# Expert blocks with stationary weights, and weighted rows placed by lower and higher expert

## The diff under test

- w0, with b0 and b1 as four columns beside it, is fetched from HBM for each block into one of six buffers. w1 is resident, and ScalarE copies the block's expert into one of four buffers. Both are the stationary operands of plain float32 products, so the hidden values come out transposed; the biases are per-partition operands of ScalarE's Silu and of VectorE's one fused add and multiply. The split into high and low parts, b1's product, and the transposes of the activation are gone.
- Each block has buffers of its own (`xb`, `yb`).
- The choice weight (by tanh of half the difference of the two logits, times half the gate) is carried in the scattered row, and the block's result is multiplied by it. The rows of `y_rows` are placed by whether the token's expert is the lower or the higher of its two, with a token's sequences side by side.
- The lower half is read back once all blocks of experts 0 to 6 have landed, the higher half once all real blocks have; idle blocks are waited for at the very end. The wait values come from the table.
- The two largest logits and their experts are found with VectorE's max and max_index.

```diff
-OPENERS = 130
+OPENERS = 125
+AHEAD = 12
+NW = 6
+NC = 4
+NS = 8
+PARTS = 4
...
@@ sync
+            sp.wait_ge(s_ends, 1)
+            landed_least = [[None] * NS, [None] * NS]
+            for part in range(2):
+                for b in range(0, NS, 4):
+                    at = part * NS + b
+                    landed_least[part][b:b + 4] = least_16(f"landed_{at}", four(ends_i[0:1, at:at + 4], mybir.EngineType.SP, 16 * NBLK))
+            for j in range(NW):
+                load_weights(j)
             sp.wait_ge(s_padw, 16 * (E + 1))
             sp.wait_ge(s_scat, 16 * 2 * B)
+            for j in range(AHEAD):
+                load_block(j)
             for j in range(NBLK):
-                if j >= NX:
-                    sp.wait_ge(s_sc2[j % NX], 16 * (j // NX))
-                load_block(j)
+                stage(load_block, j + AHEAD)
+                stage(load_weights, j + NW)
...
+            wait_landed(0)
+            sp.dma_start(yin[:, 0, :, :], yv[:, 0, :, :]).then_inc(s_yin[PARTS], 16)
+            wait_landed(1)
+            for c in range(PARTS):
+                b0, b1 = c * B // PARTS, (c + 1) * B // PARTS
+                sp.dma_start(yin[:, 1, b0:b1, :], yv[:, 1, b0:b1, :]).then_inc(s_yin[c], 16)
...
@@ scalar
             def F5(j):
+                for h in range(2):
+                    act.wait_ge(s_f4, 2 * j + h + 1)
+                    act.activation(sl[:, j % 3, h * 128:h * 128 + 128], h_bank(j, h)[:, 128:256],
+                                   ACT.Silu, bias=wb[:, j % NW, H + 2 + h:H + 3 + h]).then_inc(s_f5, 1)
...
+            for k in range(-3, NBLK):
+                stage(F2, k + 3)
                 stage(F5, k + 1)
-                stage(F2, k + 3)
+                stage(copy_w1, k + 4 if k >= -1 else -1)
...
@@ vector
+            def F6(j):
+                for h in range(2):
+                    dve.wait_ge(s_f5, 2 * j + h + 1)
+                    dve.scalar_tensor_tensor(aT[:, j % 3, h * 128:h * 128 + 128],
+                                             h_bank(j, h)[:, 0:128],
+                                             wb[:, j % NW, H + h:H + h + 1],
+                                             sl[:, j % 3, h * 128:h * 128 + 128], ALU.add, ALU.mult).then_inc(s_f6, 1)
...
+            def F10b(j):
+                dve.wait_ge(s_yr, j + 1)
+                dve.tensor_scalar(yb[:, j, :], yr[:, j % 2, :], xb[:, j, D + 1:D + 2], None,
+                                  ALU.mult).then_inc(s_f10, 1)
+
+            for k in range(0, NBLK + 2):
+                stage(load_expert, k - 1)
+                stage(F10a, k - 2)
+                stage(F6, k)
+                stage(F10b, k - 2)
...
@@ tensor
             def F4(j):
+                pe.wait_ge(s_w1b, j + 1)
+                pe.wait_ge(s_wb[j % NW], 16 * (j // NW + 1))
+                pe.wait_ge(s_f2, j + 1)
+                if j >= 2:
+                    pe.wait_ge(s_f6, 2 * j - 2)
+                for h in range(2):
+                    for n in (1, 0):
+                        w = (wb[:, j % NW, h * 128:h * 128 + 128], w1_b[:, j % NC, h * 128:h * 128 + 128])[n]
+                        ins = pe.matmul(h_bank(j, h)[:, n * 128:n * 128 + 128], w, xT[:, j % 2, :], start=True, stop=True)
+                    ins.then_inc(s_f4, 1)
...
                 stage(F4, k + 1)
                 stage(F9, k - 1)
                 stage(F1, k + 3)
-                stage(load_expert, k + 2)
-                stage(F7, k)
+                stage(load_expert, k)
```

More of the change, by code:

```diff
@@ L103, in flamingo_kernel @@
         bq_rep = sb("bq_rep", [128, 2, D])
-        vec = sb("vec", [128, 8])
-        g1b, g2b, u2, k1s, k2s, bth, tgx, tgf = (vec[:, i:i + 1] for i in range(8))
+        vec = sb("vec", [128, 10])
+        g1b, g2b, u2, k1s, k2s, bth, tgx, tgf, half_p = (vec[:, i:i + 1] for i in range(9))
         lt16 = sb("lt16", [128, 128], BF16)
@@ L157, in flamingo_kernel @@
         bcum = sb("bcum", [E, 1])
+        bcum_row = sb("bcum_row", [1, E])
         cmp = sb("cmp", [E, NBLK])
@@ L162, in flamingo_kernel @@
         r_i = sb("r_i", [1, NTAB], I32)
[L163 to L168, removed]
+        ends = sb("ends", [1, 2, NS])
+        ends_n = sb("ends_n", [1, 2, NS], I32)
+        ends_i = sb("ends_i", [1, 2 * NS], I32)
+        yin = sb("yin", [128, 2, B, D])
+        wb = sb("wb", [128, NW, WROW])
+        w1_f = sb("w1_f", [128, E, H])
+        w1_b = sb("w1_b", [128, NC, H])
         w2_f = sb("w2_f", [128, E, 2, D])
-        b0_B = sb("b0_B", [128, E, H])
         b2_B = sb("b2_B", [128, E, D])
[L172 to L185, removed]
+        xb = sb("xb", [128, NBLK, ROW])
+        xT = sb("xT", [128, 2, 128])
+        sl = sb("sl", [128, 3, H])
+        aT = sb("aT", [128, 3, H])
+        yr = sb("yr", [128, 2, D])
+        yb = sb("yb", [128, NBLK, D])
         bank = [stack.enter_context(nc.psum_tensor(f"bank{i}", [128, 512], F32)) for i in range(8)]
-        s_pack, s_cst, s_dest, s_pad, s_w2, s_b0, s_b1, s_b2 = (
-            sem("in_" + n) for n in "pack cst dest pad w2 b0 b1 b2".split())
-        s_w01 = [sem(f"in_w01_{h}") for h in range(2)]
+        s_pack, s_cst, s_dest, s_pad, s_w1, s_w2, s_b2 = (
+            sem("in_" + n) for n in "pack cst dest pad w1 w2 b2".split())
+        s_w1b = sem("block_w1_copied")
         s_x = [sem(f"in_x{q}") for q in range(NQ)]
@@ L224, in flamingo_kernel @@
         s_padz = sem("pads_zero")
[L225 to L235, removed]
+        s_xb = [sem(f"block_in{b}") for b in range(NBLK)]
+        s_wb = [sem(f"block_weights{b}") for b in range(NW)]
+        s_f1, s_f2, s_f4, s_f5, s_f6, s_f9, s_f10 = (
+            sem(n) for n in "blk_xT blk_xT_in_sbuf blk_h blk_silu blk_act blk_y blk_y_weighted".split())
+        s_yr = sem("blk_y_biased")
+        s_land = [sem(f"block_landed{b}") for b in range(NS)]
+        s_ends = sem("ends_ready")
+        s_yin = [sem(f"y_in{c}") for c in range(PARTS + 1)]
+        s_fin, s_out = sem("final_rows"), sem("stored")
+        s_gap, s_lean, s_wts = sem("logit_gaps"), sem("gap_tanh"), sem("choice_weights")
         s_v = sem("vector_step")
@@ L298, in _, with least_16, load_weights @@
             sp.wait_ge(s_table, 1)
-            first_row = four(r_i[0:1, 0:4], mybir.EngineType.SP, XS_ROWS - L)
+            expert = [None] * NTAB
+            def least_16(name, values):
+                held = [sp.alloc_register(f"{name}_{i}") for i in range(len(values))]
+                for r, v in zip(held, values):
+                    sp.reg_alu(r, v, 16, ALU.max)
+                return held
+            def load_weights(j):
+                if j % 4 == 0:
+                    expert[j:j + 4] = four(e_i[0:1, j:j + 4], mybir.EngineType.SP, E - 1)
+                if j >= NW:
+                    sp.wait_ge(s_f6, 2 * (j - NW + 1))
+                sp.dma_start(wb[:, j % NW, :], w0[bass.ds(expert[j], 1), :, :].rearrange("a p n -> p (a n)")
+                             ).then_inc(s_wb[j % NW], 16)
@@ new lines, in load_block @@
+            def load_block(j):
+                if j % 4 == 0:
+                    first_row[j:j + 4] = four(r_i[0:1, j:j + 4], mybir.EngineType.SP, XS_ROWS - L)
+                sp.dma_start(xb[:, j, :], xs[bass.ds(first_row[j], L), :]).then_inc(s_xb[j], 16)
+            first_row = [None] * NTAB
+            sp.wait_ge(s_ends, 1)
[4 more added lines that the diff above has]
+                    landed_least[part][b:b + 4] = least_16(f"landed_{at}", four(ends_i[0:1, at:at + 4], mybir.EngineType.SP, 16 * NBLK))
@@ L313, in _, with wait_landed @@
[L313 to L318, removed]
+                stage(load_block, j + AHEAD)
+                stage(load_weights, j + NW)
+            def wait_landed(part):
+                for b in range(NS):
+                    sp.wait_ge(s_land[b], landed_least[part][b])
@@ L319, in _ @@
+            wait_landed(0)
[4 more added lines that the diff above has]
+                sp.dma_start(yin[:, 1, b0:b1, :], yv[:, 1, b0:b1, :]).then_inc(s_yin[c], 16)
+            for c in range(PARTS):
+                b0, b1 = c * B // PARTS, (c + 1) * B // PARTS
                 sp.wait_ge(s_fin, c + 1)
-                sp.dma_start(ov[:, first:end, :], x_res[:, first:end, :]).then_inc(s_out, 16)
@@ L321, in _ @@
-            sp.wait_ge(s_out, 16 * len(CHUNKS))
+                sp.dma_start(ov[:, b0:b1, :], x_res[:, b0:b1, :]).then_inc(s_out, 16)
+            for b in range(NS):
+                sp.wait_ge(s_land[b], 16 * len(range(b, NBLK, NS)))
+            sp.wait_ge(s_out, 16 * PARTS)
         @block.gpsimd
@@ L379, in _ @@
                 step(scatter_row(1, 1), i - 8)
-            def scatter(j, b):
+            for j in range(NBLK):
+                if j >= NS:
+                    pool.wait_ge(s_land[j % NS], 16 * (j // NS))
                 pool.wait_ge(s_f10, j + 1)
                 pool.indirect_dma_start(
[L383 to L387, removed]
```

(139 more changed lines are left out.)

190 lines of the change are left out of this document (45 added, 145 removed).

## The computation

```python
logits = xt @ gate_w.T + gate_b                      # xt: 2048 x 128, layer-normed
top_v, top_i = jax.lax.top_k(logits, 2)              # 8 experts
h0 = jnp.einsum('td,ehd->eth', xt, w0) + b0[:, None, :]   # 256 wide
h1 = jnp.einsum('td,ehd->eth', xt, w1) + b1[:, None, :]
act = h0 * jax.nn.silu(h1)
out_all = jnp.einsum('eth,edh->etd', act, w2) + b2[:, None, :]
...
w = jax.nn.softmax(top_v, axis=-1)[:, :, None]
out = (w * sel).sum(axis=1)                          # sel: the two chosen experts' rows
...
x = x + jnp.tanh(g_ffn[0]) * out
```

## Baseline

| what | value |
|---|---|
| time, median of 3 runs (lowest to highest) | 187.31 us (186.98 to 190.13) |
| profiled execution: its time, its span | 185.78 us, 184.0 us |
| PE busy | 140.7 us, 77% |
| DVE busy | 124.5 us, 68% |
| ACT busy | 93.9 us, 51% |
| POOL busy | 85.7 us, 47% |
| chain that ended last | PE 48%, DMA 13%, issue 12%, POOL 11%, DVE 8% |
| stage of the blocks, first transpose to start of last scatter | 97.05 to 166.88 us |

### Its profile

The page is one execution under the profiler, slowest core; times in us unless marked ns, Lnnn a source line. Parts: engine busy times, 40 slices in busy tenths (PEclk is TensorE's granted clock), DMA queues, the critical chain, the costliest instruction groups (busy, mean ns, idle before and its releaser), DMA issues.

```text
span 184.0 us, 3735 instructions
## 1 busy us (share of the span) xinstructions
PE 140.7 (77%) x1033; PEld 119.7 (65%) x1033; DVE 124.5 (68%) x555; ACT 93.9 (51%) x303; POOL 85.7 (47%) x105
## 2 busy tenths in 40 slices
PE   0787899999998788331897999999899899971000
PEld 0766899999998767221894777777677677750000
DVE  0474556999899989867873777577577767750374
ACT  3333368777866743328203566556556556640470
POOL 8421100311767887887720256645545645663000
PEclk9999699999999999955599999999999999999555
DMA  5999950000011011111514022323223232211896
GB/s 175 272 298 424 386 151 2 0 0 4 31 44 48 31 59 46 46 44 59 162 51 103 14 71 80 88 78 84 74 77 84 62 102 70 62 44 43 247 266 173
DMA packets 21802, 19.11 MB, mean 104 GB/s; under 512 B 3286, under 2 KB 19750, under 8 KB 21270
## 3 DMA queue, kind: packets, MB, share of 16 engines
q1 hardware_dynamic: 18358, 13.61, 24.9%
q0 software_dynamic: 2272, 4.72, 7.6%
q10 hardware_dynamic: 1152, 0.54, 1.1%
HBM read 12.06 MB, written 6.78 MB: 102 GB/s over the span
## 4 chain that ended last, share of the span: by engine, by line
PE 48%; DMA 13%; issue 12%; POOL 11%; DVE 8%; ACT 3%; SPq 2%; ACTq 1%; DVEq 0%; POOLq 0%
POOL xs_lists L357 7%; PE bank L1117 6%; PE bank L1072 5%; PE bank L1099 4%; PE bank L1100 4%; DMA xb<-xs_lists 4%; PE bank L1101 4%; PE bank L1110 4%; DMA y_rows<-yb,xb 4%; POOL rstd L340 3%; DMA pad_i<-in_pads 3%; DMA yin<-y_rows 3%; PE bank L1087 2%; PE bank L1103 2%; SPq L317 2%
## 5 line engine op out<-in xcount | busy, mean ns | idle before, releaser
L382 POOL DMA_INDIRECT y_rows<-yb,xb x39 | 37.3, 957 | 37.5 <-DVE yb L865 37.5
L357 POOL DMA_INDIRECT xs_lists<-rows,pos x32 | 31.8, 992 | 14.3 <-issue 12.0
L853 DVE TENSOR_TENSOR hb<-bank,b_B 128x256 f32<-128x256 f32 x39 | 16.5, 424 | 20.7 <-ACT sl L517 20.7
L1117 PE MATMUL bank<-w_f,aT 128*128 x156 | 24.0, 276 | 1.1 <-ACT aT L521 1.1
L340 POOL TENSOR_TENSOR rstd<-var,halfn 128x2 f32<-128x2 f32 x16 | 11.5, 720 | 27.9 <-DVE var L575 27.7
L517 ACT ACTIVATE sl<-bank 128x256 f32<-128x256 f32 x39 | 14.9, 383 | 18.2 <-PE bank L1103 18.2
L1117 PEld LDWEIGHTS bank<-w_f,aT 128*128 128x128 f32 x156 | 20.6, 192 | 1.6 <-issue 1.6
L1099 PE MATMUL bank<-w_h,xh 128*128 x39 | 18.7, 480 | 0.6 <-DVE xl L846 0.6
L513 ACT ACTIVATE xh<-bank 128x128 fp32r<-128x128 f32 x39 | 10.8, 277 | 13.9 <-PE bank L1087 13.9
L521 ACT ACTIVATE aT<-bank 128x256 f32<-128x256 f32 x39 | 15.0, 385 | 2.5 <-PE bank L1110 2.5
L858 DVE TENSOR_TENSOR ab<-hb,sl 128x256 f32<-128x256 f32 x39 | 16.2, 415 | 0.1
(11 more groups left out here) (178 smaller groups left out, 364.6 us busy)
## 6 DMA issues: line engine op xcount, KB each, us to landing
w_f<-in_w SPq DMA_DIRECT2D x3, 1024.0 KB, 8.9
xb<-xs_lists SPq DMA_DIRECT2D x39, 66.0 KB, 1.9
b_B<-in_b SPq DMA_DIRECT2D x1, 1024.0 KB, 13.3
yin<-y_rows SPq DMA_DIRECT2D x8, 128.0 KB, 3.3
yin<-y_rows SPq DMA_DIRECT2D x4, 256.0 KB, 4.0
x_res<-in_x SPq DMA_DIRECT2D x3, 256.0 KB, 7.1
y_rows<-yb,xb POOLq DMA_INDIRECT x39, 2.7
b_B<-in_b SPq DMA_DIRECT2D x1, 512.0 KB, 13.9
```

What stands on the lines that cost most here:

```text
L357: pool.indirect_dma_start(xs, bass.IndirectOffsetOnAxis(ap=pos[:, g, k, j:j + 1], axis=0), rows[:, G * g + j, k, :], None).then_inc(s_scat ...
L382: pool.indirect_dma_start(ys, bass.IndirectOffsetOnAxis(ap=xb[:, b, D:D + 1].bitcast(I32), axis=0), yb[:, b, :], None).then_inc(s_sc2[b], 16)
L853: dve.tensor_tensor(hb[:, p, :], bank[2 + p][:, 0:H], b0e, ALU.add).then_inc(s_f6a, 1)
L1117: ins = pe.matmul(bank[6 + p][:, 0:D], aT[:, p, h * 128:h * 128 + 128], w2_f[:, e, h, :].rearrange("p a n -> p (a n)"), start=(h == 0), st ...
```

## Forecast, written ahead of the run

TensorE was taken to bound the expert blocks, GpSimd's scatters attention and routing. About 11 us off the blocks and 5 off the tail, less 1.5 for SyncE, gave net about 15 us: 172 us, range 166 to 179.

## Timing with the edit

The kernel now needs 3.9% more time.

The changed kernel took 194.38 us (median of 4 runs, 193.39 to 198.61) against 187.14 us before: a ratio of 1.0392, 95% interval 1.031 to 1.0474. It is slower by about 4%.

What follows compares the result with a forecast made beforehand.

Steps and rivals of the forecast that it cites:

- The step that failed: Attention and routing, before the expert blocks: paced by GpSimd's scatters, which stay as many; no time was added or taken off.
- The blocks' stage: 39 expert blocks, bound by TensorE: 1.5 us each, 58.5 us against about 69.8 before, about 11 us less.
- The reloads that stalled the old kernel: Block loads that waited for a scatter to free their buffer, twice stalling TensorE; one buffer per block removes these stalls.
- ScalarE's share of a block: Per expert block, three short evictions (0.28 us each) and one 256-wide copy (0.38 us): about 1.2 us.
- The tail: Final read-back: half is read during the last expert, the rest waits only for real blocks, without weighting; 5 us off.
- SyncE's longer prelude: Before the first block load, SyncE fetches 16 table values and issues six weight loads; 1.5 us charged.
- The way to the other side: Before and in the blocks: idle TensorE loses clock, blocks take 1.9 us, end about 191 us; slower by over 2%: 0.03.

## Looking back

### Why the prediction was wrong

**The main cause.** The forecast was 172 us, and 194.38 us came. The change made the stage in front of the expert blocks, attention and routing, some 14 us longer. From the first mix of the residual (VectorE's gated sum of the attention results) to the block tables it took 57.15 us before; it took 75.62 us in the changed kernel's profiled execution of 198.61 us, and 71.59 us in an execution of 194.26 us of another order of the same work with the same wait (the choice weights still ahead of the mix, the reading of the ranks moved back behind it). VectorE's order had got the choice weights ahead of the mix, and they wait for a tanh that ScalarE does only after copying the last large product of TensorE's iteration; the mix in turn opens TensorE's next iteration. So each iteration ran as one serial loop: VectorE idle 2.50 us, TensorE 1.83 us, and 8.68 us for the first such iteration at the full granted clock, where the kernel before took 6.28. Two runs show it from both sides. The kernel before, with nothing added but a spare tanh behind that copy and a wait for it ahead of the mix, took 200.95 us, 14 us more. The changed kernel with the tanh moved forward in ScalarE's order, and the reading of the ranks moved back behind the mix, took 176.74 us, 17.6 us less than as it was (0.9235 of the kernel before on the same chip), and the stage measured 56.68 us.

**The step that failed** was the sentence that attention and routing "are paced by GpSimd's scatters, which stay as many". The count of the scatters did stay, and in the kernel before the chain of waits does run through them in this stage. But it passes through VectorE's and TensorE's order too, and the change had moved steps there; they were never followed from engine to engine. The stage was left out of the sum as unchanged, and there the 14 us came.

**A second wait lay behind the first.** The reading of the ranks, also ahead of the mix, waits for a rank product that TensorE issues after its last large product. Moving it back alone gained nothing (194.87 us); with the tanh moved forward it was worth 6 us by the medians (183.04 to 176.74) and 3.5 us by the quickest executions (177.26 to 173.74).

**The clock.** In that other order of the same work, profiled at 194.26 us, TensorE's granted clock was 1.00 in the first two of the longer iterations (8.67 and 8.91 us, against 6.28 and 7.28 before), and 0.81 to 0.83 in the next three (9.90, 9.34 and 9.02 us, against 6.30, 6.36 and 5.78), after TensorE had been idle 1.3 and 2.0 us in the first two. So the fall came after the wait and made it dearer; it did not begin it. An iteration grew by 1.6 to 2.4 us at the full clock and by 3.0 to 3.6 at the lower one (means 2.0 and 3.3), so by estimate the clock's part is 1.3 us in each of the three, 4 of the 14 us; no run separates it. Idle time alone does not say when the clock falls: in the kernel before TensorE was idle 1.5 us of the iteration of 6.36 us and 1.0 us of that of 5.78, and its clock stayed at 1.00. The changed kernel's own profile had 0.71 in its second long iteration, of 11.80 us, which is most of what its stage has over 71.59 us. At the end of the stage the clock was low in both kernels, 0.52 from 90 to 100 us after and 0.50 from 80 to 88 us before. The Trainium skill, in TensorE: Matmul & The Clock Gate, Part 1: The HAM clock gate, says that the clock is either at 1.2 or at 2.4 GHz, by how busy TensorE has been; the traces agree as far as their 1.00 and 0.50 go, values between being means over both.

**VectorE's order.** Nothing but its place kept the mix waiting: the difference that the mix starts from was done at 76.94, and the next step of the mix started at 79.63, right behind the choice weights. The Trainium skill, in DVE: scalar operands, raw-bit mode, write accounting and state across instructions, section 5, calls VectorE's queue one in-order queue; the trace agrees with these 2.69 us.

**The blocks' stage: right rate, wrong sum.** A block was to take 1.5 us with TensorE as the bound; it takes 1.52. But the stage shrank by 4.5 us (69.90 to 65.39), not by 11: the forecast set 39 blocks' work against the whole stage before, filling of the pipeline included. From the first transpose to the first scatter it took 6.94 us before and 7.86 after, and the 38 intervals between scatters took 62.96 and 57.53 us. The reloads that stalled the old kernel are gone, as forecast. ScalarE's share of a block was put at 1.2 us and came to 1.32 (24.2, 16.3 and 10.8 us over 39 blocks).

**The tail: right.** 5 us were taken off; from the last scatter to the end it is 6.3 us less (17.12 to 10.80).

**The start of the blocks.** 1.5 us were charged for SyncE's longer prelude; the gap from the tables to the first transpose grew by 2.87 us, and for another reason. SyncE had issued its six weight loads (113.38 to 116.68) and then still waited 1.2 us for the scattered rows: the last scatter starts 4.59 us after the tables now, 2.76 before. The other 1.0 us lies between that scatter's start and the first block's load (2.77 us before, 3.77 after).

**The way to the other side** that was named, to about 191 us, was that SyncE's prelude leaves TensorE idle until it loses clock, and that a block takes 1.9 us (0.4 us more for each of 39 blocks make 188 us of it). A part of it happened: TensorE idled 1.90 us before the first transpose, and its granted clock was 0.63 and 0.52 in the two stretches of 2 us that followed, where it was 1.00 before. The first products of the first three blocks took 2.05, 1.37 and 1.09 us where later ones took 0.89 to 1.04, some 1.6 us in all. But TensorE waited there for rows that GpSimd had still to scatter and not for the prelude, and the blocks took 1.52 us. That the time came out near 191 us is chance: it fell on that side by a stage that the forecast had not looked at.

With that stage restored, the 176.74 us lie near the 172 of the sum, but not by its terms. In that run's profiled execution (179.90 us) the blocks' stage is 4.4 us shorter than before, the tail 6.1 us shorter, and the gap in front of the blocks 2.5 us longer: 8 us less, not 15. By the medians it was 12 us less than the kernel before on the same chip (188.77 us); what makes up the difference is open.

### What to carry to other kernels

In software pipelines over several in-order engines, the place of a small step can matter more than its length (here a tanh of 0.20 us and the wait for it cost 14 us): for each wait that a change adds, find what the engine does after it, and what the awaited step stands behind on its own engine. If those two meet in one iteration, the engines can become serial, as here. When such a wait is removed and little is gained, look for a second one behind it, and for what the moved step now holds up.

### What the hardware showed that was not expected

GpSimd's start after a wait depended on which semaphore it was. A group's scatters wait for positions, a copy and the weights, in this order in the program. Where the weights had long been there and GpSimd was free, the scatter started 0.27 to 0.28 us after the positions were done (80.60 to 80.88 in the changed kernel). Where the weights came last, it started 0.81 us after them (52.90 to 53.71 in the run that had the choice weights and the reading of the ranks behind the mix, and 54.50 to 55.31 in the one with the weights alone behind it). In one place of the changed kernel the positions came 0.31 us after the weights (105.30 and 104.99), and the scatter started at 105.80, again 0.81 us after the weights. So the longer delay goes with the weights' semaphore, and not with its coming last; why it is longer was not tried. The first scatter of each trace started 0.91 to 0.96 us after the last of the three.
